# A chunked delta-rule attention layer on eight cores: another order for VectorE's instructions in the slots of a software pipeline

## Chip, cores and metric

The kernel runs on the 8 cores of one Trainium2 chip. Each core does one of 8 sequences (256 tokens of width 256) by itself. The metric is the device time of the slowest core in microseconds.

## What is computed

Two layers, each with a residual and a layer norm. The second is a small gated feed-forward; the first is the long one: an attention layer with 32 heads of width 128, whose core is a recurrence over 256 tokens with a state of 128 x 128 per head.

```python
def _kda(q, k, v, g, beta):
    ...
    q = _l2norm(q) * scale
    k = _l2norm(k)
    ...
    def step(St, inp):
        qt, kt, vt, gt, bt = inp
        St = St * jnp.exp(gt)[..., None]
        err = jnp.einsum('bhk,bhkv->bhv', kt, St)
        St = St + bt[..., None, None] * kt[..., None] * (vt - err)[..., None, :]
        ot = jnp.einsum('bhk,bhkv->bhv', qt, St)
        return (St, ot)
```

q, k and v come from projections, a causal convolution of 4 taps and a SiLU; the decay g from two small projections and a softplus; the result is gated, normalised per head and multiplied by `wo`.

## The kernel before

The tokens of a head are cut into 2 chunks of 128, and two heads make one step: 16 steps, each with 4 chunks of 128 columns side by side. Within a chunk the recurrence becomes a triangular system, which is set up and inverted in 7 levels (blocks of 1, 2, 4, ... 64 tokens are joined pairwise). For a step `s` and a level `l` the parts that matter here are

- TensorE, `pairs_level(l, s)` (L440): products of k and q with k for the pairs of blocks;
- VectorE (DVE), `copy_low(l, s)` (L1144): a masked copy of these products out of the PSUM bank, for levels 0 to 4;
- DVE, `level_kq(l, s)` (L1125), and GpSimd, `level(l, s)` (L1364, L1367): k and q multiplied by the decays of the level, which the pairs of the next level need; both wait for the pairs of their own level;
- TensorE, `inverse_p(l, s)` (L459) and `inverse_xt(l, s)` (L497); between them DVE's `one_minus_p(l, s)` (L1152, L1157 at level 5), and behind them ScalarE's copy of the result (L851) and DVE's `turn_x(l, s)` (L1186), for which the `inverse_p` of the next level waits.

Four steps are under way at a time. Each engine runs its own function `slot(t, ...)` for t = 1 to 18, an order written out by hand: in slot t, `f` = t + 1 is the step whose projections and taps are made (`front`), `m` = t the step that begins its levels (`middle`), `b` = t - 1 the step that ends them (`back`), `o` = t - 2 the step whose output is made (`outp`), `l` = t - 3 the step whose product with `wo` is finished (`last`). In the slots t = 2, 6 and 10 (`ahead`) the decays of four later steps are prepared as well, by all four engines. Every engine works in order and waits for semaphores; nothing is reordered at run time.

The tail of DVE's slot t, with the levels 0 to 3 of step `m`, answers to the front of TensorE's slot t + 1, where the same step is `b`.

Of DVE's other operations the change touches `y_add(s, i)` (L1196, two instructions: the output product of two chunks, scaled and added; it waits for TensorE's `output_product`, L595, and TensorE's `sums` of the step three later, L403 and L407, waits for it), `residual(s)` (L1203, which TensorE's `second_u`, L561, waits for; it waits itself for `state_k`, L553), `scaled_v(s)` (L1112), and of the preparation of decays `decay_x` (L1054), `decay_exp1` (L1062) and `decay_soft` (L1068), which ScalarE's `decays` (L795) wait for.

Of the kernel before, what the change touches and what calls it, by code (L numbers as in the profile page):

```python
# [29 lines left out]
GROUP = 4  # L30
# [80 lines left out]
def attention(nc, ins, ctx, bank, x_sb, y_sb, ident, n2w, powers, onorm, ffn_w):  # L111
# [157 lines left out]
    with nc.Block() as block:  # L269
# [775 lines left out]
        def _(dve):  # L1045
# [178 lines left out]
            def slot(t, front, middle, back, outp, last, ahead):  # L1224
                f, m, b, o, l = t + 1, t, t - 1, t - 2, t - 3
                a = (t // GROUP + 1) * GROUP
                if back:
                    one_minus_p(3, b)
                if last:
                    y_add(l, 1)  # L1230
                if back:
                    copy_low(4, b)
                    level_kq(4, b)
                    turn_x(3, b)
                if outp:
                    gated_output(o)
# [14 lines left out]
                    taps(2, f)  # L1251
                if ahead:
                    decay_x(a)
                if back:
                    level_kq(6, b)
                if middle:
                    copy_low(0, m)
                if ahead:
                    decay_x(a + 1)
                    decay_x(a + 2)  # L1260
                if middle:
                    level_kq(0, m)
                if ahead:
                    decay_x(a + 3)
                    decay_exp1(a // GROUP, 0)
                if middle:
                    scaled_v(m)
                    first_level(m)
                if ahead:
                    decay_exp1(a // GROUP, 1)  # L1270
                if middle:
                    copy_low(1, m)
                    level_kq(1, m)
                if ahead:
                    decay_soft(a // GROUP, 0)
                if outp:
                    output_squares(o)
                if middle:
                    one_minus_p(1, m)
                if ahead:  # L1280
                    decay_soft(a // GROUP, 1)
                if middle:
                    copy_low(2, m)
                    turn_x(1, m)
                    level_kq(2, m)
                if outp:
                    y_add(o, 0)
                if middle:
                    one_minus_p(2, m)
                if back:  # L1290
                    residual(b)
                if middle:
                    level_kq(3, m)
                    copy_low(3, m)
                    turn_x(2, m)
# [49 lines left out]
            copy_low(3, 0)  # L1345
            turn_x(2, 0)
            run_slots(dve, slot, 1)

        @block.gpsimd
# [322 lines left out]
```

## Time and profile before

| | |
|---|---|
| median of 3 runs | 577.46 us (574.99 to 601.39) |
| the profiled execution | 570.78 us |
| span of its slowest core (core 3) | 569.0 us |
| spans of its cores | 558.8 to 569.0 us |
| busy on core 3 | TensorE 504.6, DVE 390.8, ScalarE 288.7, GpSimd 235.0 us |

One execution is profiled; times within it are microseconds from the first instruction of the core. The prologue takes the first 68 us, the 17 slots of TensorE (t = 2 to 18) the time to about 515 us, the feed-forward layer the rest. A wait is named by the waiting engine with the tile that it writes and its line, then what released it; "issue" stands where no semaphore was waited for.

### The profile page before, as it was taken

What the parts mean: (1) busy time and instruction counts of PE and PEld (TensorE: products, weight loads), DVE (VectorE), ACT (ScalarE), POOL (GpSimd) and SP (SyncE); (2) the same over time, 40 slices, a digit from 0 to 9 for tenths busy, and PEclk for the clock granted to TensorE, in tenths of its full rate; (3) what the DMA queues carried; (4) which work ended last, traced back from release to release, by engine and by line L of the source; (5) the groups of instructions that cost most, each with busy time, mean ns of one, the idle gap of its engine ahead of it and who ended that gap; (6) DMA issues with size and microseconds to landing.
All of it is one profiled execution on the core that took longest, in us unless ns stands there. A gap on an engine that the chain in (4) does not pass through costs nothing. (4 is left out here: it accounts for less than half of the span.)

```text
span 569.0 us, 26901 instructions; the slowest of 8 cores (558.8 to 569.0 us)
## 1 busy us (share of the span) xinstructions
PE 504.6 (89%) x11542; PEld 419.3 (74%) x11542; DVE 390.8 (69%) x1026; ACT 288.7 (51%) x703; POOL 235.0 (41%) x320
## 2 busy tenths in 40 slices
PE   6876989899988999698989897979998989898995
PEld 6765777787776877687877776868787768787883
DVE  1885759878866889487877798867786845423344
ACT  3723446864635476555555577645564553342110
POOL 3043353454544553354545435635563663310000
PEclk9958879979998999899999999999998987999999
DMA  5994011121212111212021111111100000000000
GB/s 154 279 307 123 4 31 57 30 69 31 68 32 77 32 59 30 65 34 68 32 77 32 60 30 56 34 60 31 59 13 22 3 24 2 3 1 2 0 1 18
DMA packets 23686, 30.03 MB, mean 53 GB/s; under 512 B 4688, under 2 KB 16144, under 8 KB 23568
## 3 DMA queue, kind: packets, MB, share of 16 engines
q1 hardware_dynamic: 23568, 28.31, 16.5%
q8 instruction: 92, 1.51, 1.0%
q14 instruction: 26, 0.21, 0.1%
HBM read 28.04 MB, written 0.26 MB: 50 GB/s over the span
## 5 line engine op out<-in xcount | busy, mean ns | idle before, releaser
L1364 POOL TENSOR_TENSOR ksuf<-ksuf,totals 128x256 f32<-128x256 f32 x96 | 67.5, 704 | 193.5 <-PE bank L440 193.5
L1078 DVE SCALAR_TENSOR_TENSOR conv<-bank,conv_all,conv 128x253 f32<-128x253 f32 (+2 forms) x288 | 124.6, 474 | 7.9 <-issue 0.4
L386 PE MATMUL bank<-hT,w_qkv 128*128 128x256 f32 x384 | 101.0, 409 | 2.8 <-issue 2.4
L1125 DVE TENSOR_TENSOR kq<-kq,totals 128x512 f32<-128x512 f32 x96 | 74.2, 773 | 15.9 <-PE bank L440 15.9
L386 PEld LDWEIGHTS bank<-hT,w_qkv 128*128 128x128 f32 x384 | 72.5, 198 | 14.2 <-issue 3.1
L440 PE MATMUL bank<-kq,ksuf 128*32 128x32 f32 (+2 forms) x2944 | 69.6, 209 | 6.3 <-issue 5.8
L440 PEld LDWEIGHTS bank<-kq,ksuf 128*32 128x32 f32 (+1 forms) x2944 | 53.8, 118 | 24.7 <-issue 21.2
L806 ACT ACTIVATE conv<-bank,conv_all 128x256 f32<-128x256 f32 x96 | 40.1, 471 | 38.4 <-PE bank L386 38.0
L851 ACT ACTIVATE X_low<-bank 128x64 f32<-128x64 f32 x64 | 14.4, 225 | 63.8 <-PE bank L497 63.8
L497 PE MATMUL bank<-X_low,IP_low 32*32 32x16 f32 x2048 | 31.2, 182 | 17.4 <-issue 11.8
L1144 DVE COPY_PREDICATED low<-masks_low,bank 128x128 f32<-128x128 int32 x80 | 27.9, 349 | 21.5 <-PE bank L440 21.5
L497 PEld LDWEIGHTS bank<-X_low,IP_low 32*32 32x32 f32 x2048 | 24.5, 108 | 20.5 <-issue 16.1
L1367 POOL TENSOR_TENSOR totals<-totals 128x128 f32<-128x128 f32 (+4 forms) x80 | 38.9, 487 | 0.0
L92 PE MATMUL bank<-ident 128*128 128x128 f32 x178 | 29.8, 312 | 8.7 <-DMA ident<-in_identity 4.4
L1364 POOL TENSOR_TENSOR ksuf<-ksuf,decay 128x256 f32<-128x256 f32 x16 | 19.6, 1223 | 43.2 <-DVE kq L1125 39.4
L459 PE MATMUL bank<-X_low,low 32*32 32x16 f32 x2048 | 29.8, 182 | 7.3 <-DVE X_low L1186 3.5
L459 PEld LDWEIGHTS bank<-X_low,low 32*32 32x32 f32 x2048 | 23.3, 109 | 17.0 <-issue 13.1
L595 PE MATMUL bank<-w_on,z_T 128*128 128x256 f32 x128 | 35.4, 399 | 0.2 <-issue 0.2
L92 PEld LDWEIGHTS bank<-ident 128*128 128x128 f32 x178 | 26.0, 218 | 10.8 <-DMA ident<-in_identity 4.4
L1186 DVE STREAM_TRANSPOSE X_low<-X_low 128x128 f32<-128x128 f32 x64 | 19.6, 306 | 19.4 <-ACT X_low L851 19.3
L1196 DVE SCALAR_TENSOR_TENSOR y_sb<-bank,f_norm,y_sb 128x256 f32<-128x256 f32 x64 | 27.8, 476 | 6.3 <-PE bank L595 6.0
L1373 POOL TENSOR_TENSOR kq<-ksuf,decay 128x512 f32<-128x512 f32 x16 | 20.3, 1268 | 19.6 <-ACT ksuf L822 19.6
(158 smaller groups left out, 1024.7 us busy)
## 6 DMA issues: line engine op xcount, KB each, us to landing
w_qkv<-in_w_qkv SPq DMA_DIRECT2D x48, 256.0 KB, 3.8
w_o<-in_wo SPq DMA_DIRECT2D x16, 256.0 KB, 2.8
w<-in_w SPq DMA_DIRECT2D x3, 1024.0 KB, 12.6
g_b<-in_g_b SPq DMA_DIRECT2D x16, 128.0 KB, 2.1
f_b<-in_f_b SPq DMA_DIRECT2D x13, 128.0 KB, 3.9
gate_T<-in_gate SPq DMA_DIRECT2D x1, 704.0 KB, 15.9
up_T<-in_up SPq DMA_DIRECT2D x1, 704.0 KB, 10.5
down_T<-in_down SPq DMA_DIRECT2D x1, 640.0 KB, 10.4
```

The source lines that it names most:

```text
L92: pe.matmul(into[:, 0:P], ident[:, :], ident[:, :], start=True, stop=True)
L386: mm = pe.matmul(projected(i, s)[:, e * S:(e + 1) * S], w_qkv[:, s % 2, i, k, e * HD:(e + 1) * HD], hT[:, k, :], start=(k == 0), stop=(k = ...
L440: mm = pe.matmul(ab_view(l)[c:c + w, :, n, into], ksuf[:, s % 2, n * P + c:n * P + c + w], rhs[:, :, :, 1, :], start=True, stop=True)
L459: mm = pe.matmul(PB[rows, n * HB:(n + 1) * HB], low[rows, l, n * BLK:(n + 1) * BLK], halves(X_low[rows, s % 2, 0, n * BLK:(n + 1) * BLK], ...
L497: mm = pe.matmul(XTB[rows, n * HB:(n + 1) * HB], IP_low[rows, l - 1, n * BLK:(n + 1) * BLK], halves(X_low[rows, s % 2, 1, n * BLK:(n + 1) ...
L595: mm = pe.matmul(MB[1][:, n * D:(n + 1) * D], z_T[:, chunk(2 * i + n)], w_on[:, i, :], start=True, stop=True)
L806: op = act.activation(conv[:, i, e * S:(e + 1) * S], projected(i, s)[:, e * S:(e + 1) * S], ACT.Copy, scale=conv_all[:, i, head, TAPS - 1: ...
L1078: op = dve.scalar_tensor_tensor(out=acc, in0=projected(i, s)[:, e * S:(e + 1) * S - back], scalar=conv_all[:, i, head, TAPS - 1 - back:TAP ...
L1125: dve.tensor_tensor(view, view, tot.unsqueeze(1).unsqueeze(3).to_broadcast([P, 2, r, m]), ALU.mult).then_inc(kq_up, 1)
L1144: dve.copy_predicated(out, mask, src).then_inc(b_ready, 1)
L1364: pool.tensor_tensor(view, view, right.unsqueeze(2).to_broadcast([P, right.shape[1], m]), ALU.mult).then_inc(ks_up, 1)
L1367: pool.tensor_tensor(total(s, l + 1), tot[:, :, 0], tot[:, :, 1], ALU.mult).then_inc(total_up, 1)
```

## The change

The order of DVE's calls in `slot` is changed; no other engine's, and no operation, operand or wait.

```diff
                 if back:
                     one_minus_p(3, b)
+                    level_kq(4, b)
                 if last:
                     y_add(l, 1)
                 if back:
                     copy_low(4, b)
-                    level_kq(4, b)
                     turn_x(3, b)
...
                 if ahead:
                     decay_x(a)
-                if back:
-                    level_kq(6, b)
                 if middle:
                     copy_low(0, m)
+                if back:
+                    level_kq(6, b)
                 if ahead:
                     decay_x(a + 1)
                     decay_x(a + 2)
                 if middle:
+                    scaled_v(m)
+                if ahead:
+                    decay_exp1(a // GROUP, 0)
+                if middle:
                     level_kq(0, m)
                 if ahead:
                     decay_x(a + 3)
-                    decay_exp1(a // GROUP, 0)
                 if middle:
-                    scaled_v(m)
                     first_level(m)
                 if ahead:
                     decay_exp1(a // GROUP, 1)
                 if middle:
                     copy_low(1, m)
-                    level_kq(1, m)
                 if ahead:
                     decay_soft(a // GROUP, 0)
+                if middle:
+                    level_kq(1, m)
                 if outp:
                     output_squares(o)
                 if middle:
                     one_minus_p(1, m)
+                    copy_low(2, m)
                 if ahead:
                     decay_soft(a // GROUP, 1)
                 if middle:
-                    copy_low(2, m)
+                    level_kq(2, m)
                     turn_x(1, m)
-                    level_kq(2, m)
                 if outp:
                     y_add(o, 0)
+                if back:
+                    residual(b)
                 if middle:
                     one_minus_p(2, m)
-                if back:
-                    residual(b)
-                if middle:
                     level_kq(3, m)
```

In the rows below the level can be told by the shape: a `kq` of level l is 128 x (256 / 2^l) x 2^l, so 128x128x4 is level 2 and 128x32x16 level 4; `y_sb` is `y_add`, `IP_low` is `one_minus_p`, `X_low<-X_low` is `turn_x`, `low<-masks_low` is `copy_low`, `r<-r_tok` is `residual`.

On DVE, in the tail of an ordinary slot (t = 3) before:

```order
L1144 COPY_PREDICATED low<-masks_low,bank 128x2x16x4
L1186 STREAM_TRANSPOSE X_low<-X_low 128x128
L1125 TENSOR_TENSOR kq<-kq,totals 128x128x4
L1196 SCALAR_TENSOR_TENSOR y_sb<-bank,f_norm,y_sb 128x256 x2
L1152 SCALAR_TENSOR_TENSOR IP_low<-bank,eye_low 128x16x4
L1203 TENSOR_TENSOR r<-r_tok,bank 128x256
L1125 TENSOR_TENSOR kq<-kq,totals 128x64x8
```

and in the changed kernel:

```order
L1144 COPY_PREDICATED low<-masks_low,bank 128x2x16x4
L1125 TENSOR_TENSOR kq<-kq,totals 128x128x4
L1186 STREAM_TRANSPOSE X_low<-X_low 128x128
L1196 SCALAR_TENSOR_TENSOR y_sb<-bank,f_norm,y_sb 128x256 x2
L1203 TENSOR_TENSOR r<-r_tok,bank 128x256
L1152 SCALAR_TENSOR_TENSOR IP_low<-bank,eye_low 128x16x4
L1125 TENSOR_TENSOR kq<-kq,totals 128x64x8
```

The turn has changed places with level 2 of `kq`, and the residual with `one_minus_p(2)`.

On DVE, at the head of the next slot (t = 4) before:

```order
L1152 SCALAR_TENSOR_TENSOR IP_low<-bank,eye_low 128x8x8
L1196 SCALAR_TENSOR_TENSOR y_sb<-bank,f_norm,y_sb 128x256 x2
L1144 COPY_PREDICATED low<-masks_low,bank 128x2x4x16
L1125 TENSOR_TENSOR kq<-kq,totals 128x32x16
L1186 STREAM_TRANSPOSE X_low<-X_low 128x128
L1212 SCALAR_TENSOR_TENSOR z_T<-gate_th,bank 128x512
```

and in the changed kernel:

```order
L1152 SCALAR_TENSOR_TENSOR IP_low<-bank,eye_low 128x8x8
L1125 TENSOR_TENSOR kq<-kq,totals 128x32x16
L1196 SCALAR_TENSOR_TENSOR y_sb<-bank,f_norm,y_sb 128x256 x2
L1144 COPY_PREDICATED low<-masks_low,bank 128x2x4x16
L1186 STREAM_TRANSPOSE X_low<-X_low 128x128
L1212 SCALAR_TENSOR_TENSOR z_T<-gate_th,bank 128x512
```

Level 4 of `kq` has moved past the masked copy and the two additions, to the place right behind `one_minus_p(3)`.

On DVE, in the tail of a slot that prepares decays (t = 2; `soft<-soft,expx` is `decay_soft`, `f_arg` is `output_squares`) before:

```order
L1144 COPY_PREDICATED low<-masks_low,bank 128x2x32x2
L1125 TENSOR_TENSOR kq<-kq,totals 128x256x2
L1068 TENSOR_TENSOR soft<-soft,expx 128x1024
L1219 SCALAR_TENSOR_TENSOR f_arg<-bank,sq_eps 128x4
L1152 SCALAR_TENSOR_TENSOR IP_low<-bank,eye_low 128x32x2
L1068 TENSOR_TENSOR soft<-soft,expx 128x1024
L1144 COPY_PREDICATED low<-masks_low,bank 128x2x16x4
L1186 STREAM_TRANSPOSE X_low<-X_low 128x128
L1125 TENSOR_TENSOR kq<-kq,totals 128x128x4
```

and in the changed kernel:

```order
L1144 COPY_PREDICATED low<-masks_low,bank 128x2x32x2
L1068 TENSOR_TENSOR soft<-soft,expx 128x1024
L1125 TENSOR_TENSOR kq<-kq,totals 128x256x2
L1219 SCALAR_TENSOR_TENSOR f_arg<-bank,sq_eps 128x4
L1152 SCALAR_TENSOR_TENSOR IP_low<-bank,eye_low 128x32x2
L1144 COPY_PREDICATED low<-masks_low,bank 128x2x16x4
L1068 TENSOR_TENSOR soft<-soft,expx 128x1024
L1125 TENSOR_TENSOR kq<-kq,totals 128x128x4
L1186 STREAM_TRANSPOSE X_low<-X_low 128x128
```

The first half of the softplus now stands ahead of level 1 of `kq`, the second half behind the masked copy of level 2.

## Rows read from the trace of the kernel before

**Rows 1.** Spans and mean granted TensorE clock of the cores: the slowest.

```profile
core 3: 569.0 us, clock 0.944
```

**Rows 2.** Page, busy time and share of the span, with instructions.

```profile
PE 504.6 (89%) x11542; PEld 419.3 (74%) x11542; DVE 390.8 (69%) x1026; ACT 288.7 (51%) x703; POOL 235.0 (41%) x320
```

**Rows 3.** TensorE's waits by releaser: us in total, times, longest us.

```profile
PE bank L497 <- issue: 11.8, 10, 2.5
...
PE bank L497 <- DVE IP_low L1152: 4.1, 4, 2.0
PE bank L459 <- DVE X_low L1186: 3.5, 4, 1.6
...
PE bank L459 <- DVE low L1144: 0.7, 2, 0.5
```

**Rows 4.** TensorE in order of time, an ordinary slot: start, us, engine, line, count.

```profile
255.79 0.46 PE L440 MATMUL bank<-kq,ksuf 128*32 128x32 f32 x32
256.18 0.44 PE L497 MATMUL bank<-X_low,IP_low 32*32 32x16 f32 x32
...
258.82 0.46 PE L440 MATMUL bank<-kq,ksuf 128*32 128x32 f32 x32
259.33 0.44 PE L497 MATMUL bank<-X_low,IP_low 32*32 32x16 f32 x32
259.70 0.71 PE L561 MATMUL bank<-r,X 128*128 128x128 f32 x4
...
261.67 0.46 PE L440 MATMUL bank<-kq,ksuf 128*32 128x32 f32 x32
...
264.07 0.31 PE L403 MATMUL bank<-ones,prods 128*32 128x8 f32 x16
```

**Rows 5.** DVE in the same stretch.

```profile
258.18 0.88 DVE L1196 SCALAR_TENSOR_TENSOR y_sb<-bank,f_norm,y_sb 128x256 f32<-128x256 f32 x2 [0.27 <-issue]
258.97 0.22 DVE L1152 SCALAR_TENSOR_TENSOR IP_low<-bank,eye_low 128x64 f32<-128x64 f32 x1
259.11 0.41 DVE L1203 TENSOR_TENSOR r<-r_tok,bank 128x256 f32<-128x256 f32 x1
259.43 1.15 DVE L1125 TENSOR_TENSOR kq<-kq,totals 128x512 f32<-128x512 f32 x1
...
261.94 0.87 DVE L1196 SCALAR_TENSOR_TENSOR y_sb<-bank,f_norm,y_sb 128x256 f32<-128x256 f32 x2
...
262.92 0.69 DVE L1125 TENSOR_TENSOR kq<-kq,totals 128x512 f32<-128x512 f32 x1
```

**Rows 6.** GpSimd in the same stretch: levels 3 and 4.

```profile
259.40 0.64 POOL L1364 TENSOR_TENSOR ksuf<-ksuf,totals 128x256 f32<-128x256 f32 x1 [2.04 <-PE bank L440]
...
262.25 0.63 POOL L1364 TENSOR_TENSOR ksuf<-ksuf,totals 128x256 f32<-128x256 f32 x1 [1.56 <-PE bank L440]
```

**Rows 7.** DVE in the tail of slot t = 6, which prepares decays.

```profile
222.35 1.09 DVE L1125 TENSOR_TENSOR kq<-kq,totals 128x512 f32<-128x512 f32 x1
223.37 1.42 DVE L1068 TENSOR_TENSOR soft<-soft,expx 128x1024 f32<-128x1024 f32 x1
...
224.91 1.21 DVE L1068 TENSOR_TENSOR soft<-soft,expx 128x1024 f32<-128x1024 f32 x1
```

**Rows 8.** TensorE's waits in the slot behind it.

```profile
225.14 0.44 PE L497 MATMUL bank<-X_low,IP_low 32*32 32x16 f32 x32 [0.69 <-DVE IP_low L1152]
...
231.81 0.44 PE L459 MATMUL bank<-X_low,low 32*32 32x16 f32 x32 [1.57 <-DVE X_low L1186]
...
235.56 0.40 PE L497 MATMUL bank<-X_low,IP_low 32*32 32x16 f32 x13 [2.54 <-issue]
```

**Rows 9.** ScalarE there: the first decays, and the copy before the turn.

```profile
224.82 0.91 ACT L795 ACTIVATE decay<-soft,negA_all 128x256 f32<-128x256 f32 x2 [0.78 <-DVE soft L1068]
...
231.09 0.22 ACT L851 ACTIVATE X_low<-bank 128x64 f32<-128x64 f32 x1
```

**Rows 10.** Busy time by engine, granted clock, 235 to 239 us.

```profile
235.00:239.00 4.00, 3.44 (x45) 3.18 (x48) 0.46 (x2) 1.56 (x4) 0.67 (x1) 0.57 0.09 21
```

More of the change, by code:

```diff
@@ L1253, in slot @@
                     decay_x(a)
+                if middle:
+                    copy_low(0, m)
                 if back:
                     level_kq(6, b)
-                if middle:
-                    copy_low(0, m)
                 if ahead:
@@ L1272, in slot @@
                     copy_low(1, m)
-                    level_kq(1, m)
                 if ahead:
                     decay_soft(a // GROUP, 0)
+                if middle:
+                    level_kq(1, m)
                 if outp:
@@ L1282, in slot @@
                 if middle:
-                    copy_low(2, m)
+                    level_kq(2, m)
                     turn_x(1, m)
-                    level_kq(2, m)
                 if outp:
                     y_add(o, 0)
-                if middle:
-                    one_minus_p(2, m)
                 if back:
@@ L1292, in slot @@
                 if middle:
+                    one_minus_p(2, m)
                     level_kq(3, m)
```

## The prediction

> **What bounds the kernel now.** I read the spans of the cores first [rows 1]: the slowest core spans 569.0 us in an execution that took 570.78 us, so 1.8 us lie around the span, and the steps below are made on that core. Next came the busy time by engine [rows 2]: TensorE is busy 89% of the span, VectorE (DVE) 69%. So TensorE is the engine to watch, and an order of DVE can matter only where TensorE stands idle for DVE, or where the new order makes it stand. TensorE's waits come third [rows 3]. The largest items are not waits for anybody: "issue" means that the matmul had no semaphore to wait for, and the ten of L497 alone are 11.8 us. What DVE is blamed for is small: 4.1 us at L497 (for 1 - P, L1152), 3.5 us at L459 (for the turned X, L1186) and 0.7 us at L459 (for the masked copy, L1144). That is 8.3 us in all, of which the longest of the first, 2.0 us, lies ahead of the slots, in the prologue that the change leaves alone. About 6.3 us, 1.1% of the span, is the most that a better order of DVE could give back directly.
>
> This view leaves out waits of under about 0.15 us, so I read one ordinary slot in order of time, TensorE and DVE side by side [rows 4, 5]. The tail of DVE's slot t = 7 lies at 250 to 261 us. TensorE's groups of 32 small matmuls that need nobody follow one another in 0.39 us: level 2 of the pairs at 255.79, `inverse_xt(1)` at 256.18 [rows 4]. But from level 3 of the pairs (258.82) to `inverse_xt(2)` (259.33) it is 0.51 us. DVE's `one_minus_p(2)` starts at 258.97 and takes 0.22 us, to 259.19 [rows 5]; 0.14 us later TensorE goes on. So in an ordinary slot TensorE already waits 0.12 us for this one instruction, below what the wait view shows. What is ahead of it on DVE is the pair of additions `y_add(0)` from 258.18, which could not start earlier: it waited for TensorE's own product.
>
> **The change part by part.** No instruction is added or removed; the same ones stand in another order. So the cost is that of what is now late, minus what is now early.
>
> *Residual ahead of one_minus_p(2).* The subtraction L1203 starts at 259.11 and the next DVE instruction at 259.43: it occupies DVE for 0.32 us. In the new order it stands between `y_add(0)` and `one_minus_p(2)`, which then starts at 258.97 + 0.32 = 259.29 and ends at 259.51, and `inverse_xt(2)` starts at 259.65 in place of 259.33 [rows 4, 5]. What the subtraction itself releases, `second_u`, comes behind `inverse_xt(2)` on TensorE (259.70 now), so nothing uses its earlier end. The price is 0.32 us of TensorE per slot, about 0.3 where the addition can start a few hundredths sooner because of the next edit. The slots t = 2 to 15 have both steps: 14 x 0.3 = 4.2 us at most. Not all of it can count: in the slots whose tail has the long wait at L459 (below) it vanishes in that wait, and where an "issue" stall stands next to L497 (ten such stalls in 16 slots [rows 3]) the stall may shrink by as much, if the instructions that it waits for come at a fixed time. I take half of the slots: 7 x 0.3 = 2.1 us, bounds 0 and 4.2.
>
> *Level 4 decayed ahead of y_add(1) and copy_low(4).* `level_kq(4)` waits for level 4 of the pairs, which ends at 261.67 + 0.46 = 262.13 [rows 4]; GpSimd, which waits for the same, starts at 262.25 [rows 6], so I let DVE start there too. At 0.69 us, what it takes now at 262.92, it ends at 262.94; the additions (0.87 us) end at 263.81, and 0.14 us later, at 263.95, TensorE may start `sums`, which waits for them and starts at 264.07 now [rows 4, 5]. So they become late by nothing, with 0.12 us to spare. But `level_kq` takes 1.15 us when GpSimd's level runs beside it: so at 259.43, where GpSimd had started at 259.40 [rows 5, 6]. Then `sums` is 0.46 - 0.12 = 0.34 us late, in 13 slots (t = 3 to 15) 4.4 us. Bounds 0 and 4.4; I take 0, the row of the same instruction. The masked copy of level 4 and the turn behind it come later by what the two ahead of them take, and `inverse_p(4)` follows only behind `sums`. That level 4 is decayed earlier serves nobody: its user stands behind `sums` as well.
>
> A sentence on that collision from the Trainium skill, the page SBUF — State Buffer, section Who interferes with whom: a VectorE instruction with two inputs in SBUF and a GpSimd instruction that reads SBUF exclude one another for their whole length, and the one that starts first goes through. The pair at 259.4 agrees in kind: the later one, DVE's, takes 1.15 us, near its own 0.69 us behind the 0.64 us of GpSimd's [rows 6], and GpSimd's is not lengthened. By that rule the new place is a race for one semaphore: if DVE wins, 0 us, if GpSimd wins, the 4.4 us.
>
> *Masked copy 0 ahead of level 6; scaled v ahead of level 0; level 2 ahead of turn_x(1).* In an ordinary slot these swap neighbours, none of which TensorE waits for [rows 3]: no line of L440 for a decayed kq is there, and only 0.7 us of L459 for a masked copy. The first two only reorder a stretch with the same end. In the third, `level_kq(2)` moves into the time in which DVE waits for ScalarE's copy. If the cover is thinner than that, the price is a few tenths per slot: bounds -0.5 and +1 us in all, value 0.
>
> *The slots that prepare decays (t = 2, 6, 10).* Here `decay_soft(0)` (1.42 us) is put ahead of `level_kq(1)` (1.09 us), and `copy_low(2)` ahead of `decay_soft(1)` [rows 7]. Now TensorE waits 0.69 us for `one_minus_p(1)` at 225.14 and 1.57 us for the turned X at 231.81 [rows 8]. The first wait stays: before `one_minus_p(1)` stand the same instructions in another order, so that TensorE now waits for `level_kq(1)` one group earlier instead. The second goes back over ScalarE [rows 9]: the copy that the turn needs runs at 231.09, at the end of a stretch that starts when `decay_soft(0)` releases the first decays at 224.82. Put ahead, `decay_soft(0)` ends about 1 us sooner; but ScalarE's third decay needs `decay_soft(1)`, which now has to wait for `copy_low(2)` and so for the delayed level 2 of the pairs, and ends at about 226.5 in place of 224.91 + 1.21 = 226.12. I take 0 for the three slots together; bounds -5.2 (what [rows 3] has of these two waits outside the prologue: 4.1 - 2.0 at L497 and two waits of 1.57 us at L459, all gone) and +0.6 (`decay_x(a + 3)`, now behind `level_kq(0)`, keeping TensorE's next projection by 0.2 us).
>
> Sum on the profiled execution: 570.78 + 2.1 = 572.9 us. That execution was quicker than the runs shown: their median is 577.46 us, the lowest 574.99. The next median should be like these, so I put the 2.1 us on the middle of the two, 576.2: **578.3 us**.
>
> **The rivals.**
>
> *The stalls absorb it: no change* (576.2 us). For it: "issue" stalls are a larger item than all waits for DVE [rows 3], and they come in every slot, so a delay of 0.3 us can come out of the next. Against: the two nearest groups in the slot shown have no such stall, and from 258.45 on TensorE runs without one.
>
> *The gain: the waits in the slots t = 2, 6, 10 go* and TensorE's clock with them. The wait of 1.57 us is followed by a stall of 2.5 us and by a stretch of a mean granted clock of 0.57 (235 to 239 us [rows 10]), most of it at the lower of the two levels, 1.2 GHz in place of 2.4; 4 x 0.43 = 1.7 us of TensorE. If the waits and two such stretches went, and the 2.1 us were absorbed: 576.2 - 5.2 - 3.4 = 567.6 us. Against: the working above leaves ScalarE's chain where it is.
>
> *GpSimd wins the race for the level 4* in all slots, and the first edit costs all 14: 576.2 + 4.2 + 4.4 = 584.8 us, 1.5% and still within what can be told.
>
> *Slower, by the clock.* Every added pause of TensorE, 0.12 + 0.3 us ahead of `inverse_xt(2)`, comes to lie beside an "issue" stall, and the two together bring a stretch at half speed like that at 235 us, at 1.7 us each. It decides from the point where one more such stretch comes in at least six of the 14 slots: 576.2 + 4.2 + 6 x 1.7 = 590.6 us. Against: the pause there was 1.57 and then 2.5 us long, while the 0.69 us at 225.14 was followed by no such fall [rows 8, 10].
>
> *That the change doesn't do what it says* can be left out: the rows of the order show each move.
>
> **How the numbers follow.** Forecast (0 to 4.2 us lost) 0.58; absorbed 0.18; a gain 0.11, of which 0.04 is over 2%; GpSimd wins 0.08; clock 0.05. About 2%, 11.5 us, is what a measurement of this kernel can tell from no change. Faster 0.04, same 0.90, slower 0.06. The range goes down to 568 (most of the gain, or an execution as quick as the profiled one with half of it) and up to 587 (GpSimd wins on top of the median, with the noise of the runs).
>
> **What would show it.** Right: in an ordinary slot `inverse_xt(2)` begins 0.14 us behind `one_minus_p(2)`, with some 0.45 us idle ahead of it, so that L497 <- L1152 grows from 4.1 us to about 7; `level_kq(4)` begins with the end of its pairs and `sums` does not wait; the wait at L459 for the turned X stays near 1.6 us in the slots behind t = 6 and 10. Wrong: no growth at L497; a wait of `sums` (L403) for L1196; the 1.57 us gone; or a granted clock that differs by more than 0.01 on most cores.

## The result, and the profile after

The changed kernel takes 585.46 us (median of 6 runs, 581.35 to 597.56), the kernel before 577.37 us (6 runs); the ratio is 1.0167, interval 1.0126 to 1.0209. In a second set of runs the ratio is 1.0120, 1.0040 to 1.0201. By these two measures the change costs 1.2 to 1.7%; forecast were 578.3 us, or 0.4% over the middle that the prediction worked from, in a range from 568 to 587. The first ratio is larger than that of the two medians, 1.0140, because it leaves slow executions out and counts the profiled one of the kernel before, 570.78 us.

The profiled execution of the changed kernel took 586.69 us; its slowest core is core 4. The view of the cores, then the busy time on the page [rows 1, 2]:

```profile
core 4: 584.9 us, clock 0.928
```

```profile
PE 512.4 (88%) x11542; PEld 424.2 (73%) x11542; DVE 400.4 (68%) x1026; ACT 289.1 (49%) x703; POOL 245.3 (42%) x320
```

TensorE's waits by releaser on that core (us in total, times, longest), the answer to [rows 3]:

```profile
PE bank L497 <- issue: 9.8, 9, 2.6
PE bank L459 <- issue: 7.7, 3, 2.9
PE bank L497 <- DVE IP_low L1152: 6.5, 14, 1.9
...
PE bank L459 <- DVE X_low L1186: 4.4, 7, 1.1
...
PE bank L440 <- DVE kq L1125: 2.8, 4, 0.8
PE bank L407 <- issue: 2.6, 2, 1.9
PE bank L459 <- DVE low L1144: 2.4, 4, 1.2
```

The reader is to see three things. L497 <- L1152 has grown from 4.1 to 6.5 us, as forecast, and from 4 times to 14. But a line that did not exist has come, L440 waiting for a decayed kq (2.8 us), and L459 <- L1144 has gone from 0.7 to 2.4 us: waits for the edits that the prediction had put at nothing. And the largest items are still stalls in which TensorE waits for no semaphore.

An ordinary slot, TensorE in order of time, core 4 [rows 4]:

```profile
266.74 0.46 PE L440 MATMUL bank<-kq,ksuf 128*32 128x32 f32 x32
267.59 0.44 PE L497 MATMUL bank<-X_low,IP_low 32*32 32x16 f32 x32 [0.39 <-DVE IP_low L1152]
...
272.26 0.31 PE L403 MATMUL bank<-ones,prods 128*32 128x8 f32 x16
...
273.35 0.21 PE L403 MATMUL bank<-ones,prods 128*32 128x8 f32 x4 [0.64 <-issue]
```

and DVE in the same stretch [rows 5]:

```profile
266.90 0.41 DVE L1203 TENSOR_TENSOR r<-r_tok,bank 128x256 f32<-128x256 f32 x1
267.23 0.22 DVE L1152 SCALAR_TENSOR_TENSOR IP_low<-bank,eye_low 128x64 f32<-128x64 f32 x1
...
270.37 0.69 DVE L1125 TENSOR_TENSOR kq<-kq,totals 128x512 f32<-128x512 f32 x1 [0.16 <-PE bank L440]
270.98 0.87 DVE L1196 SCALAR_TENSOR_TENSOR y_sb<-bank,f_norm,y_sb 128x256 f32<-128x256 f32 x2
```

From level 3 of the pairs to `inverse_xt(2)` it is now 267.59 - 266.74 = 0.85 us, before it was 0.51: 0.34 us later, where 0.32 was worked out. `level_kq(4)` starts with the end of its pairs and takes 0.69 us, here and in all 16 steps on all 8 cores, so DVE wins the race against GpSimd every time. The additions end at 271.85, and `sums` starts at 272.26 without a wait.

In the slot behind t = 6 the waits have changed places [rows 8]:

```profile
232.75 0.46 PE L440 MATMUL bank<-kq,ksuf 128*32 128x32 f32 x32 [0.79 <-DVE kq L1125]
236.14 0.44 PE L459 MATMUL bank<-X_low,low 32*32 32x16 f32 x32 [1.07 <-DVE X_low L1186]
237.36 0.44 PE L497 MATMUL bank<-X_low,IP_low 32*32 32x16 f32 x32 [0.39 <-DVE IP_low L1152]
239.75 0.44 PE L459 MATMUL bank<-X_low,low 32*32 32x16 f32 x32 [0.44 <-DVE X_low L1186]
246.25 0.43 PE L459 MATMUL bank<-X_low,low 32*32 32x16 f32 x26 [2.44 <-issue]
```

Two waits of 0.69 and 1.57 us, 2.26 us, have become four of 2.69 us. The stretch at the lower clock that follows is there as before, 0.57 as in [rows 10] (busy times of the engines, then the granted clock):

```profile
246.00:250.00 4.00, 3.75 (x34) 2.85 (x34) 1.03 (x7) 0.00 (x0) 0.00 (x0) 0.57 0.33 102
```

### The profile page after: what moved, and what is told of

Its sections match the earlier page's. It is cut to its first block and busy times, and to the rows that moved or that the text cites. A ratio compares the mean times of both kernels' runs of the same rounds, so it can differ in the third digit from the quotient of the medians.

```text
span 584.9 us, 26901 instructions; the slowest of 8 cores (571.2 to 584.9 us)
## 1 busy us (share of the span) xinstructions
PE 512.4 (88%) x11542; PEld 424.2 (73%) x11542; DVE 400.4 (68%) x1026; ACT 289.1 (49%) x703; POOL 245.3 (42%) x320
## 3 DMA queue, kind: packets, MB, share of 16 engines
q8 instruction: 92, 1.51, 1.1%
## 5 line engine op out<-in xcount | busy, mean ns | idle before, releaser
L1366 POOL TENSOR_TENSOR ksuf<-ksuf,totals 128x256 f32<-128x256 f32 x96 | 80.4, 838 | 193.8 <-PE bank L440 193.8
L386 PE MATMUL bank<-hT,w_qkv 128*128 128x256 f32 x384 | 107.7, 429 | 2.3 <-issue 1.8
L386 PEld LDWEIGHTS bank<-hT,w_qkv 128*128 128x128 f32 x384 | 76.7, 210 | 15.4 <-issue 2.8
L440 PE MATMUL bank<-kq,ksuf 128*32 128x32 f32 (+2 forms) x2944 | 69.7, 209 | 8.0 <-issue 4.6
L440 PEld LDWEIGHTS bank<-kq,ksuf 128*32 128x32 f32 (+1 forms) x2944 | 53.9, 118 | 27.0 <-issue 20.2
L497 PE MATMUL bank<-X_low,IP_low 32*32 32x16 f32 x2048 | 31.5, 183 | 17.0 <-issue 9.8
L459 PE MATMUL bank<-X_low,low 32*32 32x16 f32 x2048 | 30.4, 183 | 14.6 <-issue 7.7
L459 PEld LDWEIGHTS bank<-X_low,low 32*32 32x32 f32 x2048 | 23.9, 110 | 25.3 <-issue 19.1
L1369 POOL TENSOR_TENSOR totals<-totals 128x128 f32<-128x128 f32 (+4 forms) x80 | 40.9, 511 | 0.0
L1144 DVE COPY_PREDICATED low<-masks_low,bank 128x128 f32<-128x128 int32 x80 | 27.6, 345 | 18.0 <-PE bank L440 17.8
L497 PEld LDWEIGHTS bank<-X_low,IP_low 32*32 32x32 f32 x2048 | 24.7, 109 | 20.8 <-issue 17.1
L1366 POOL TENSOR_TENSOR ksuf<-ksuf,decay 128x256 f32<-128x256 f32 x16 | 13.5, 843 | 47.5 <-DVE kq L1125 47.5
L1152 DVE SCALAR_TENSOR_TENSOR IP_low<-bank,eye_low 128x64 f32<-128x64 f32 x64 | 14.1, 220 | 26.4 <-PE bank L459 26.2
```

Source lines behind the costliest of these rows:

```text
L386: mm = pe.matmul(projected(i, s)[:, e * S:(e + 1) * S], w_qkv[:, s % 2, i, k, e * HD:(e + 1) * HD], hT[:, k, :], start=(k == 0), stop=(k = ...
L440: mm = pe.matmul(ab_view(l)[c:c + w, :, n, into], ksuf[:, s % 2, n * P + c:n * P + c + w], rhs[:, :, :, 1, :], start=True, stop=True)
L459: mm = pe.matmul(PB[rows, n * HB:(n + 1) * HB], low[rows, l, n * BLK:(n + 1) * BLK], halves(X_low[rows, s % 2, 0, n * BLK:(n + 1) * BLK], ...
L497: mm = pe.matmul(XTB[rows, n * HB:(n + 1) * HB], IP_low[rows, l - 1, n * BLK:(n + 1) * BLK], halves(X_low[rows, s % 2, 1, n * BLK:(n + 1) ...
L1144: dve.copy_predicated(out, mask, src).then_inc(b_ready, 1)
L1366: pool.tensor_tensor(view, view, right.unsqueeze(2).to_broadcast([P, right.shape[1], m]), ALU.mult).then_inc(ks_up, 1)
```

## The experiments

One execution of a kernel differs from the next in the clock that its cores are granted, by more than the edits are worth. So beside the ratio each kernel is given by its *offset at equal clock*, worked out from the spans and mean clocks of all 8 cores that each run lists: through 64 executions of the kernel before (512 points) goes a straight line, 570.1 us at a clock of 0.94, and 2.5 us less for each 0.01 of clock; the offset is the mean distance of a kernel's cores from it, with the standard error over the executions whose number stands behind it. The kernel before itself lies at -0.1, -0.4, +0.8 and -0.4 us in its four sets of runs, so a single offset under about 1 us is not told from none; the last column takes off the kernel before of the same set, and its error is that of both.

A clock that a kernel lowers itself is taken out with the rest, so it has to be looked at beside the offset. From set to set the clock of the kernel before went from 0.932 to 0.959; only kernels of one set can be compared in it. The changed kernel had 0.934 against 0.945 (± 0.006 on the difference), level 4 and copy ahead 0.953 and scaled v half 0.952 against 0.959 (± 0.001), the early copy of X 0.956 against 0.949 (± 0.004). At 2.5 us for 0.01 these are 2.7, 1.5 and 1.7 us lost and 1.6 us gained on top of the offsets: of some 6.4 us that the changed kernel lost in the second set, 3.7 lie at equal clock and 2.7 in the clock.

| kernel | ratio to before (interval) | offset at equal clock, us | less the kernel before of its set |
|---|---|---|---|
| changed kernel | 1.0167 (1.0126 to 1.0209) | +5.0 ± 0.2 (5) | - |
| changed kernel, again | 1.0120 (1.0040 to 1.0201) | +3.3 ± 0.9 (4) | +3.7 ± 1.0 |
| before, a blank line added | 1.0063 (1.0007 to 1.0118) | 0.0 ± 0.9 (5) | +0.1 ± 1.0 |
| residual alone | 0.9995 (0.9935 to 1.0055) | -0.7 ± 0.6 (7) | -0.7 ± 0.7 |
| softplus alone | 1.0068 (1.0004 to 1.0132) | +1.8 ± 0.3 (5) | +1.8 ± 0.5 |
| level 4 alone | 0.9994 (0.9913 to 1.0074) | +1.5 ± 0.3 (2) | +0.7 ± 0.4 |
| head alone | 1.0059 (1.0011 to 1.0106) | +1.7 ± 0.4 (9) | +0.9 ± 0.5 |
| turn alone | 1.0039 (0.9995 to 1.0084) | +1.0 ± 0.4 (12) | +0.2 ± 0.5 |
| changed, residual back | 1.0120 (1.0027 to 1.0213) | +4.2 ± 0.2 (4) | +4.2 ± 0.4 |
| changed, softplus back | 1.0148 (1.0038 to 1.0259) | +2.3 ± 0.4 (3) | +2.8 ± 0.7 |
| changed, level 4 back | 1.0066 (1.0015 to 1.0116) | +2.5 ± 0.3 (8) | +3.0 ± 0.6 |
| changed, head back | 1.0104 (0.9999 to 1.0210) | +2.3 ± 0.4 (3) | +2.7 ± 0.7 |
| level 4 and copy ahead | 1.0057 (1.0017 to 1.0096) | +2.0 ± 0.3 (9) | +2.4 ± 0.3 |
| copy ahead | 0.9967 (0.9923 to 1.0011) | -0.5 ± 0.5 (8) | -0.1 ± 0.5 |
| head, copy half | 1.0001 (0.9962 to 1.0039) | +0.1 ± 0.3 (11) | +0.5 ± 0.4 |
| head, scaled v half | 1.0032 (0.9993 to 1.0071) | +0.9 ± 0.4 (11) | +1.3 ± 0.5 |
| copy of X early (ScalarE) | 0.9892 (0.9813 to 0.9970) | -4.1 ± 0.7 (3) | -4.9 ± 0.8 |

The five edits alone add up to -0.7 + 1.8 + 1.5 + 1.7 + 1.0 = 5.3 us; the whole lies at 5.0 and 3.3, over its nine executions 4.2. Taken out of it, the residual gives back 0.0, softplus 1.9, level 4 1.7 and the head 1.9 us. By the last column the five add up to 3.0 us (± 1.6), the whole is 3.7 (± 1.0), and taken out of it softplus gives back 0.9, level 4 0.7 and the head 1.0. So within their errors the prices add, and they lie where the forecast had none; but what a single edit costs is known to about 1 us only.

**The same kernel again.** A blank line added to the kernel before: how far two equal kernels come out apart.

> The kernel before with one empty line more: every theory expects a ratio of 1.000, and the width of what is measured tells what a difference of less than 1% is worth here. Clock theory: the time that TensorE spends at its lower clock is about that of the profile of before (51 us per core in the mean). If the longer time at the lower clock in the profile of the changed kernel (82 us) is only how one execution happens to fall, this one may show it too, with no waits added.

Measured: 1.0063, with an interval that leaves out 1. What follows: a ratio within 0.6% of 1 says nothing here by itself; that is why the offsets stand beside it (0.0 for this one). The clock theory of the expectation is not put aside by it: in the profiled executions TensorE was at the lower of its two levels for 53 us on the mean core in the kernel before, 54 in this copy, and 63 and 70 in the two of the changed kernel.

**The residual.** Alone on the kernel before, and taken back in the changed one:

```diff
                     y_add(o, 0)
+                if back:
+                    residual(b)
                 if middle:
                     one_minus_p(2, m)
-                if back:
-                    residual(b)
-                if middle:
                     level_kq(3, m)
```

> The kernel before with one edit of the change alone: residual ahead of one_minus_p(2). Theory of the waits, one for one: the step from level 3 of the pairs to inverse_xt(2) grows by 0.33 us in the ordinary slots, 3 to 4 us in all, ratio 1.006. Theory that the clock doubles it: the same waits, but 8 to 15 us more at the lower clock per core, ratio 1.011 or more. Rival, that the slots which prepare decays carry the loss: ratio 1.000 to 1.003, with stalls smaller by what the waits add.

> The changed kernel with residual put back behind one_minus_p(2). Waits one for one: the 0.39 us at L497 in the ordinary slots go, and of the 9.6 us that the change costs about 4 us with them: ratio 1.010. Clock theory with the residual as its cause: the larger part goes, ratio 1.005 or less. Rival, the slots which prepare decays: ratio 1.014 or more.

Measured: nothing, in both, within the errors. TensorE's waits with the residual alone, slowest core (core 7):

```profile
PE bank L497 <- DVE IP_low L1152: 8.4, 17, 1.8
PE bank L497 <- issue: 8.0, 7, 2.5
```

The wait is there, 8.4 us where it was 4.1; the stalls at the same line have shrunk from 11.8 to 8.0 us [rows 3]. Together they were 15.9 us and are 16.4. Over all lines, on the mean of the 8 cores and in the slots t = 2 to 16, the waits are 10.9 us against 7.4 in the kernel before and 7.9 in its copy with the blank line, the stalls 24.7 against 28.1 and 31.3. One slot shows how. All the idle times of TensorE that are listed from the first stall to the next slot, with the residual alone:

```profile
266.92 0.81 PE L595 MATMUL bank<-w_on,z_T 128*128 128x256 f32 x3 [0.42 <-issue]
269.31 0.44 PE L497 MATMUL bank<-X_low,IP_low 32*32 32x16 f32 x32 [0.39 <-DVE IP_low L1152]
274.76 0.21 PE L403 MATMUL bank<-ones,prods 128*32 128x8 f32 x4 [0.32 <-issue]
279.13 0.39 PE L497 MATMUL bank<-X_low,IP_low 32*32 32x16 f32 x25 [0.55 <-issue]
```

and in the kernel before, the same slot on its slowest core:

```profile
257.26 0.81 PE L595 MATMUL bank<-w_on,z_T 128*128 128x256 f32 x3 [0.24 <-issue]
264.99 0.21 PE L403 MATMUL bank<-ones,prods 128*32 128x8 f32 x4 [0.46 <-issue]
269.64 0.39 PE L497 MATMUL bank<-X_low,IP_low 32*32 32x16 f32 x25 [0.82 <-issue]
```

0.42 + 0.39 + 0.32 + 0.55 = 1.68 us, against 0.24 + 0.12 (the wait too short for the view) + 0.46 + 0.82 = 1.64 us. The new wait came out of the two stalls behind it.

**The softplus.** `decay_soft(0)` ahead of `level_kq(1)` and `copy_low(2)` ahead of `decay_soft(1)`, alone and taken back:

```diff
                     copy_low(1, m)
-                    level_kq(1, m)
                 if ahead:
                     decay_soft(a // GROUP, 0)
+                if middle:
+                    level_kq(1, m)
...
                     one_minus_p(1, m)
+                    copy_low(2, m)
                 if ahead:
                     decay_soft(a // GROUP, 1)
                 if middle:
-                    copy_low(2, m)
```

> The kernel before with decay_soft(0) ahead of level_kq(1) and copy_low(2) ahead of decay_soft(1) alone, which acts in the slots t = 2, 6 and 10. Waits one for one: TensorE waits 0.8 us for level_kq(1) and 1.1 us for the turned X three times, less what it waited there before: between 0 and 2 us, ratio 1.000 to 1.003. Rival, that these slots carry the loss (longer waits, each followed by a stretch at the lower clock): ratio 1.008 or more, and the time at the lower clock grows in the slots that follow t = 2, 6 and 10.

> The changed kernel with decay_soft and copy_low(2) put back to their old places. Alone they made +1.2 us at equal clock. If the slots that prepare decays carry the loss, at most 2 us of the 5.3 us are left; if they carry their own 1.2 us alone, 4 us are left; if the parts help one another, something between.

Measured: 1.8 us alone, 1.9 us when taken out (0.9 by the last column). Alone, the waits in the slots behind t = 6 and 10 are 0.79 and 0.32 us (for a decayed kq), up to 0.55 (1 - P) and 0.97 (the turned X) on most cores. On the mean core the waits in the slots behind t = 2, 6 and 10 are 1.7, 2.3 and 2.6 us, together 6.7, against 5.2 in the kernel before and 5.5 in its copy; the stalls there are 4.9 us, against 4.5 and 5.0. So new waits of 1.2 to 1.5 us stand beside a price of 1.8, most of it in the slot behind t = 2. Taken out of the changed kernel, the edit takes less of them along: 6.5 us become 6.0.

**The changed kernel again.**

> The changed kernel itself, beside three of its variants on one chip. In the four runs so far, spans of cores fall by 2.7 us for each 0.01 of granted clock; at equal clock the kernel before again lay at -0.3 us, the residual alone at -0.4 us, the changed kernel at +5.3 us, and with the residual undone at +4.4 us. If the cost is of waits and other than the residual's, this one lies at +4 to +6 us again, whatever its clock. If the +5.3 us was of that chip or day, it lies within 1 us of 0.

Measured: 1.0120, and +3.3 us at equal clock, a little under what was expected; the loss is real, and its first measure was on the high side.

**The head of the slot.** Taken back, alone, and in halves: the first half is the swap of the masked copy with level 6, the second the rest.

```diff
+                if middle:
+                    copy_low(0, m)
                 if back:
                     level_kq(6, b)
-                if middle:
-                    copy_low(0, m)
...
                 if middle:
+                    scaled_v(m)
+                if ahead:
+                    decay_exp1(a // GROUP, 0)
+                if middle:
                     level_kq(0, m)
                 if ahead:
                     decay_x(a + 3)
-                    decay_exp1(a // GROUP, 0)
                 if middle:
-                    scaled_v(m)
                     first_level(m)
```

> The changed kernel with copy_low(0), level_kq(6), scaled_v, decay_exp1(0) and level_kq(0) back in their old order. I gave these moves 0 us (bounds -0.5 and +1). If that holds, 5 us are left at equal clock. If level 0 of kq, now late by the 0.6 us of scaled_v, is what is missed, the new waits of TensorE in the slot t = 15 (0.47 us for L1125 and 1.17 us for the masked copy) go, and 1 to 3 us of the 5.3 us with them.

> The kernel before with one edit alone, at the head of the slot: masked copy 0 ahead of level 6 of kq, scaled v and the first exponential of the softplus ahead of level 0, the last decay_x behind it. Theory that each edit has its own price (the study so far: taking this one out of the changed kernel gives back some 2 us at equal clock): +1 to +2 us here, with TensorE's project(0) 0.1 us later in the slots t = 2, 6, 10 and a wait for a masked copy or a decayed kq that was not there. Rival, the edit costs only together with the others (it makes DVE late for what level 1 then waits for): 0 +- 0.5 us.

> Half of the edit at the head of the slot: masked copy 0 ahead of level 6 of kq, nothing else. Theory (this half makes levels 6 of kq late by the 0.2 to 0.3 us of the masked copy, behind which DVE's whole row stands unchanged): 0 to +0.5 us at equal clock, and in the last slot with a middle step, t = 16 of TensorE, the waits stay as before (0.63 and 0.2 to 0.8 us). Rival: this half carries the 2.0 us of the whole edit, and t = 16 shows 0.47 and 1.17 us.

> The other half: scaled v and the first exponential of the softplus ahead of level 0 of kq, the last decay_x behind it. Theory (this half makes level 0 late by the length of scaled v in every slot, and all that follows from level 0): +1.5 to +2 us at equal clock, with the waits of 0.47 us at L440 for kq and 1.17 us at L459 for the masked copy in TensorE's slot t = 16 and the small ones at L459 (0.17 us). Rival: 0 +- 0.5 us.

Measured: 1.7 us alone, 1.9 us when taken out; the halves 0.1 and 0.9 us (by the last column 0.9, 1.0, 0.5 and 1.3). TensorE's slot t = 15 (two of the expectations call it t = 16), the first that has no projection to make any more (L386; the one ahead of these pairs takes 1.99 us), with the whole edit (core 3):

```profile
460.32 0.46 PE L440 MATMUL bank<-kq,ksuf 128*32 128x32 f32 x32 [0.47 <-DVE kq L1125]
462.96 0.45 PE L459 MATMUL bank<-X_low,low 32*32 32x16 f32 x32 [1.17 <-DVE low L1144]
```

with the second half alone (core 6):

```profile
452.49 0.46 PE L440 MATMUL bank<-kq,ksuf 128*32 128x32 f32 x32 [0.19 <-DVE kq L1125]
455.13 0.44 PE L459 MATMUL bank<-X_low,low 32*32 32x16 f32 x32 [1.17 <-DVE low L1144]
```

and in the kernel before (core 3):

```profile
448.70 0.41 PE L527 MATMUL bank<-ident,ksuf 128*128 128x128 f32 x2 [0.63 <-POOL ksuf L1364]
450.69 0.44 PE L459 MATMUL bank<-X_low,low 32*32 32x16 f32 x32 [0.18 <-DVE low L1144]
```

Without that projection nothing covers a late level 0, and 0.63 + 0.18 us (on three cores 0.63 + 0.77) become 1.64 us; with the first half alone they stay as before. Waits of 0.16 to 0.21 us for a masked copy in the slots t = 2 and t = 5 come with the whole edit only, on most cores. On the mean core all waits of that slot are 1.6 us, against 1.0 and 1.2 in the kernel before and its copy, and those for the masked copy in t = 2 and 5 add 0.3: 0.8 to 0.9 us, as much as the last column gives and half of the 1.7. The waits show that the second half carries most of what is seen; between the offsets of the halves and of the whole, the error leaves room.

**Level 4.** Taken back, alone, and alone in two other doses: with the masked copy of level 4 ahead of `y_add(1)` as well, and with that copy alone.

```diff
                     one_minus_p(3, b)
+                    level_kq(4, b)
                 if last:
                     y_add(l, 1)
                 if back:
                     copy_low(4, b)
-                    level_kq(4, b)
```

> The changed kernel with level_kq(4) back behind copy_low(4). I gave this move 0 us, with 4.4 us as its upper bound. In the profile of the changed kernel level_kq(4) takes 0.69 us in its new place and TensorE's sums do not wait for the additions behind it, so by the waits 5 us are left at equal clock. If it costs in a way that the waits of TensorE do not show (GpSimd's level 4 late, ScalarE or the taps late), 1 to 3 us go.

> The kernel before with one edit alone: level 4 of kq decayed right behind 1 - P of level 3, ahead of y_add(1). Read-ahead theory (TensorE's queue stands longer at the semaphore of y_add(1), so that it reads its next instructions later and the stall inside sums, which waits for nobody, grows): no wait of sums for L1196 in the list, but the stall at L407 in TensorE's slot t = 9 grows from 0.8 to 1.4 us or more on most cores, and so in t = 11 and 13; at equal granted clock the cores span 1 to 2 us more than those of the kernel before (ratio 1.002 to 1.004). Rival, no cost (the edit costs only together with others): stall at L407 stays at 0.8 us, 0 +- 0.5 us at equal clock. Rival of the prediction, GpSimd wins the race for the buffer: level_kq(4) takes 1.15 us, and sums waits 0.3 us for L1196 in every slot.

> The kernel before with level 4 of kq and the masked copy of level 4 both ahead of y_add(1). Read-ahead theory, a larger dose: y_add(1) ends some 0.2 us later than with level 4 alone, so the stall at L407 in TensorE's slot t = 9 goes from 0.8 us (before) past 1.56 us (level 4 alone) to 1.75 us; +1.0 to +2 us at equal clock. Rival (the stall is set by something else in that order): the stall stays at 1.56 us or falls back.

> The kernel before with the masked copy of level 4 alone ahead of y_add(1). Read-ahead theory, a small dose: y_add(1) ends 0.2 us later, and since TensorE's queue passes its semaphore 0.16 us after the one ahead of it, the stall at L407 in slot t = 9 grows by 0.05 to 0.2 us only; 0 to +0.5 us at equal clock. Rival (any later y_add brings the whole step): 1.5 us of stall, +1 us.

Measured: 1.5 us alone (two executions only), 1.7 us when taken out, 2.0 us with both ahead, none with the copy (by the last column 0.7, 0.7, 2.4 and -0.1). No wait for `y_add` is listed anywhere. But in TensorE's slot t = 9 the stall inside `sums` goes with the delay: median over the 8 cores 0.83 us before, 1.16 with the copy, 1.56 with level 4, 1.90 with both; 1.56 in the changed kernel and 0.97 in it with level 4 back. In the slots t = 11 and 13, which the expectation named as well, it does not follow (0.19 to 0 us and 0.64 to 0.81 with level 4). The rows, core 0, level 4 alone: DVE's additions; where TensorE's queue left the semaphores of `outputs` (L569) and of `y_add` (L52, the helper of the wait), with the durations in ns and then the first and last start in us; and TensorE itself:

```profile
292.74 0.87 DVE L1196 SCALAR_TENSOR_TENSOR y_sb<-bank,f_norm,y_sb 128x256 f32<-128x256 f32 x2
```

```profile
L569 PEldq EVENT_SEMAPHORE  x1: 51/51/51, 292.8 to 292.8; - x1
```

```profile
L52 PEldq EVENT_SEMAPHORE  x1: 51/51/51, 293.6 to 293.6; - x1
```

```profile
294.49 0.31 PE L403 MATMUL bank<-ones,prods 128*32 128x8 f32 x16
...
297.02 0.26 PE L407 MATMUL bank<-q_silu,ksuf 128*32 128x32 f32 x5 [1.56 <-issue]
```

The same in the kernel before, core 0, semaphores and stall:

```profile
L569 PEldq EVENT_SEMAPHORE  x1: 51/51/51, 285.8 to 285.8; - x1
```

```profile
L52 PEldq EVENT_SEMAPHORE  x1: 51/51/51, 285.9 to 285.9; - x1
```

```profile
289.30 0.26 PE L407 MATMUL bank<-q_silu,ksuf 128*32 128x32 f32 x5 [0.83 <-issue]
```

With both ahead, core 0:

```profile
L52 PEldq EVENT_SEMAPHORE  x1: 51/51/51, 287.6 to 287.6; - x1
```

```profile
291.24 0.26 PE L407 MATMUL bank<-q_silu,ksuf 128*32 128x32 f32 x5 [2.03 <-issue]
```

The queue of TensorE runs ahead of its array. Before, it came to `y_add`'s semaphore 0.1 us after it had left that of `outputs`, and went on; with level 4 ahead it stood there for 0.8 us, until the additions ended at 293.61. It was through 0.8 us ahead of the first matmul of `sums`, so no wait shows. Yet the stall ends 3.4 us behind the semaphore in the first two kernels and 3.6 us in the third (297.02 - 293.6, 289.30 - 285.9, 291.24 - 287.6): the end of the stall goes with the queue, not with the array. So it does on all 8 cores of these kernels, of the changed one, of it with level 4 back, and of those with the copy or the blank line: 3.4 us from the semaphore to the end of the stall, on some cores 3.6 or 3.9, while from the first matmul of `sums` it is 1.8 to 3.4 us.

What stands between is a packet of 16.4 KB on the queue of instructions: there it starts 0.9 to 1.7 us behind the semaphore, takes about 1 us, and the stall ends 1.2 to 1.6 us after it. The same holds beyond this slot: of the 4936 stalls in the slots of all 18 kernels profiled, on all cores, 4573 end 1.2 to 1.6 us behind the end of such a packet, where 92 packets in some 570 us would by chance leave 6 in 100 there. So most of TensorE's stalls are waits for its next instructions.

The Trainium skill, page Runtime: NRT & Kernel Launch, section Instruction fetch mechanics, says that an engine's instruction memory is refilled in blocks of 16 KiB, 256 instructions, while the engine works on the block before, and that the engine's rate of issue hides this. The size agrees with the trace of the kernel before, 1.51 MB in 92 packets on core 0, 16.4 KB each (packets, MB, share):

```profile
q8 instruction: 92, 1.51, 1.1%
```

That it is hidden the rows don't bear out, and the measurement decides: 0.83 to 2.03 us stood open in this one place on core 0, and some 28 to 31 us in the slots of the kernel before and its copy. What is shown for level 4 is thus the growth of one stall, 0.83 to 1.56 us; that is its price by the last column, and half of it by the other.

**The turn.** `level_kq(2)` ahead of `turn_x(1)`, alone:

```diff
                     copy_low(2, m)
-                    turn_x(1, m)
                     level_kq(2, m)
+                    turn_x(1, m)
```

> The kernel before with one edit alone: level 2 of kq ahead of turn_x(1). Theory: the turn is 0.3 to 0.7 us late only in slot t = 2, where nothing covers it (a wait of 0.69 us at L459 for X_low was seen there in the changed kernel); elsewhere DVE waits for ScalarE's copy anyway: 0 to +0.7 us in all at equal clock. Rival, the turn is late in most slots (0.2 us each): +3 us and a list with ten or more waits L459 <- X_low.

Measured: 1.0 ± 0.4 us, by the last column 0.2 ± 0.5. In TensorE's first slot, t = 2 (core 4; 0.15 us before, on all cores):

```profile
75.21 0.44 PE L459 MATMUL bank<-X_low,low 32*32 32x16 f32 x32 [0.69 <-DVE X_low L1186]
```

The slots behind t = 6 and 10 show 0.21 us of the same wait on all cores, and no other has one: 0.54 + 2 x 0.21 = 1.0 us. The listed waits agree with the first offset and are within two errors of the second.

**A copy of ScalarE early.** Another edit, of ScalarE's order, on the kernel before: the copy for which the turned X waits in the slots t = 2, 6, 10.

```diff
+                if middle:
+                    copy_xt(2, m)
                 if ahead:
                     decays(a + 3)
-                if middle:
-                    copy_xt(2, m)
                 if back:
                     copy_u1(b)
```

> The kernel before with one edit of ScalarE's order in place of DVE's: copy_xt(2) ahead of the last decays (and of the table load behind them) in the slots t = 2, 6, 10. The wait of 1.57 us for the turned X in the slots behind should go, since the copy can start some 2.2 us sooner. Theory A (a wait that is listed is worth its length): -4 to -4.7 us at equal clock, ratio 0.992. Theory B (the stalls of TensorE's queue behind it grow by what the wait is shortened, as they shrank behind the late residual): the wait goes, the stalls 'issue' in the same slots grow, and -1 to 0 us remain.

Measured: ratio 0.9892, interval 0.9813 to 0.9970, on three executions; that is further from 1 than the two equal kernels came apart. ScalarE and then TensorE in the slot behind t = 6, core 7 [rows 8, 9]:

```profile
237.31 0.23 ACT L851 ACTIVATE X_low<-bank 128x64 f32<-128x64 f32 x1
237.56 0.91 ACT L795 ACTIVATE decay<-soft,negA_all 128x256 f32<-128x256 f32 x2
238.48 1.28 ACT L798 ACT_TABLE_LOAD   x1
```

```profile
237.63 1.03 PE L595 MATMUL bank<-w_on,z_T 128*128 128x256 f32 x4
238.59 0.44 PE L459 MATMUL bank<-X_low,low 32*32 32x16 f32 x32
```

The copy no longer stands behind the decays and the load of a table; `inverse_p(3)` starts without a wait, where it waited 1.57 us, and L459 <- X_low is gone from this core's list. In the slots t = 2 to 16 the idle time for other engines is 4.1 us on the mean core, against 7.4 and 7.9 in the kernel before and its copy with the blank line; the stalls are 28.9 us, against 28.1 and 31.3. So theory B, by which the stalls grow by what the wait is shortened, finds no support; the gain, -4.1 or -4.9 us, is what theory A gave, within its error.

## Why the prediction missed, step by step

- *TensorE bounds the kernel, and DVE's direct share is small*: right, but it was read as a bound for what DVE's order can cost. It bounds only what it can give back by listed waits; that an order of DVE matters through TensorE's queue too, with no wait for DVE, was left out.
- *Residual ahead of one_minus_p(2), 2.1 us*: the mechanism was right to a few hundredths (0.32 us worked out, 0.34 seen, and nearly as much in most slots), and the term was mis-sized: it measured nothing. (Its count of 14 slots is one short, since DVE's slot t = 1 has both steps too.) The prediction saw that a stall may shrink by as much but let only half of the slots do it; in fact the sum of wait and stall at L497 went from 15.9 to 16.4 us.
- *Level 4 ahead of y_add(1), 0 us*: this step failed. The race was called rightly (0.69 us), and `sums` does not wait, as said; the test was the wrong one. "0.12 us to spare" was counted to the first matmul of `sums`, but what became late was the queue, which with level 4 ahead passes that semaphore 0.8 us ahead of the matmul. Measured: 0.7 to 1.5 us alone, 0.7 to 1.7 us in company, inside the bounds of 0 and 4.4.
- *The head and the turn, 0 us, bounds -0.5 and +1*: failed, and most likely its bound too. 1.7 + 1.0 us, or 0.9 + 0.2 by the last column of the table; the new waits seen are 0.8 + 1.0 us. "None of which TensorE waits for" was read from a list that leaves out short margins: the masked copy already stood in it with 0.7 us, and the decayed kq was in time by less than the edit moved it. The cover was missing where the pipeline fills and drains (t = 2 and t = 15), slots that had not been looked at one by one.
- *The slots that prepare decays, 0 us*: mis-sized, 0.9 to 1.9 us, over the bound of +0.6. That the first wait would only move to `level_kq(1)` was right (0.79 us at L440). That the wait of 1.57 us would stay was not: it was split into 1.07 us, for the turn of level 1, which now stands behind `decay_soft(1)` and level 2, and 0.44 us.
- *The rivals.* That the stalls absorb it was true of the residual and of nothing else. GpSimd does not win the race. The clock, which was to cost a stretch at half speed in six slots or more, has a part: the sign that had been named, a difference of more than 0.01 on most cores, is there in the two profiled executions (5 of 8 cores; 0.944 and 0.928 on the slowest), and in the second set the mean clock was 0.011 lower, 2.7 us. That the added pauses bring it about was not shown; two kernels with a part of the edits had a lower clock as well.
- *The sum.* Forecast 2.1 us, all in the residual; measured 4.2 us at equal clock (3.7 in its own set), all in the four others, and the clock beside it. That 585.46 us still lies in the range is luck: its upper end was made for GpSimd winning the race.

What stays open: the price of a single edit within about 1 us, and with it whether there is more to the head, the softplus and level 4 than the waits and the one stall shown; and what lowers the clock. The stalls of one profiled execution can't settle the first, as those of two equal kernels differ by 3.2 us.

## What to carry to other kernels

Before an instruction is put ahead of one that releases another engine, ask not when the released work starts but when that engine's queue comes to the semaphore: a queue that is held up reads its next instructions later, and the price appears as a stall further on that names nobody. "Nobody waits for it" has to be read slot by slot, the first and the last of a pipeline first, since a list of waits leaves out what was only just in time. And the long listed wait was the better place to look: one copy moved past a table load gave back 4.1 us at equal clock, where five edits around short margins together cost 4.2.

## What was not expected of the hardware

In the slot t = 9 a stall without a releaser has an end tied to a semaphore that the queue passed 3.4 to 3.9 us earlier, with a packet of instructions between. So such stalls move in both directions: a wait of the array in front of them is swallowed (0.39 us in 1.68 that stayed), and a delay of the queue that no matmul feels makes them longer (0.83 to 1.56 to 1.90 us with the dose). And the mean clock of one and the same kernel differed between sets of runs by 0.026 (0.932 to 0.959), at 2.5 us for 0.01 some 6.5 us, more than the change costs at equal clock.
